# Key bias of the second cross-attention: from TensorE to GpSimd and VectorE, with the small steps of the feed-forward moved behind it

**Profile.** One profiled execution on the slowest core, in us unless ns is written; L12 is line 12 of the kernel. 1 busy time (PEld: TensorE's weight loads), 2 busy tenths in 40 slices (PEclk: granted clock), 3 DMA queues, 4 the chain that ended last, 5 costly groups with the idle time before them and its releaser, 6 DMA issues.

```text
span 602.4 us, 9296 instructions
## 1 busy us (share of the span) xinstructions
PE 530.2 (88%) x3332; PEld 302.4 (50%) x3332; DVE 452.6 (75%) x1175; ACT 263.4 (44%) x458; POOL 134.5 (22%) x101
## 2 busy tenths in 40 slices
PE   7798999999999999999999835565679999999876
PEld 5344766666666666666665501122224655555422
DVE  6689857674872467666465789999996788888785
ACT  4540365555541244244242347545422444444552
POOL 8623000000000000120000019999990100000100
PEclk9899899999998999999999975987799999999999
DMA  5100440000100000100000000000001000000001
GB/s 133 28 13 0 130 116 3 1 1 3 44 1 1 0 2 0 36 4 2 0 1 1 1 0 0 0 1 1 0 0 45 1 2 2 3 2 1 2 4 32
DMA packets 10769, 9.28 MB, mean 15 GB/s; under 512 B 2050, under 2 KB 9540, under 8 KB 10724
## 3 DMA queue, kind: packets, MB, share of 16 engines
q1 hardware_dynamic: 10724, 8.69, 5.1%
HBM read 6.98 MB, written 0.52 MB: 12 GB/s over the span
## 4 chain that ended last, share of the span: by engine, by line
PE 63%; DVE 24%; issue 6%; ACT 4%; POOL 2%; POOLq 0%; DVEq 0%; ACTq 0%
PE PS L1177 19%; PE PS L1203 9%; PE PS L734 9%; DVE PS L1746 5%; PE PS L797 5%; DVE VA L1759 4%; PE PS L782 3%; PE PS L773 3%; DVE PS L1752 2%; PE PS L471 2%; PE PS L754 2%; PE PS L807 1%; DVE SCR L1019 1%; PE PS L710 1%; DVE XN L267 1%
## 5 line engine op out<-in xcount | busy, mean ns | idle before, releaser
L1177 PE MATMUL PS<-XNT,KSA 128*128 128x512 f32 x256 | 121.2, 608 | 0.0
L964 ACT ACTIVATE E<-PS 128x512 f32<-128x512 f32 x128 | 71.2, 596 | 67.2 <-PE PS L782 41.4
L1191 DVE TENSOR_TENSOR E<-E,PS 128x512 f32<-128x512 f32 x64 | 43.9, 687 | 58.2 <-ACT E L1185 57.3
L1185 ACT ACTIVATE E<-PS 128x512 f32<-128x512 f32 x64 | 38.1, 597 | 108.6 <-PE PS L1177 108.4
L782 PE MATMUL PS<-QM,KP 32*128 32x256 f32 x512 | 81.3, 399 | 0.8 <-ACT E L964 0.8
L734 PE MATMUL PS<-KP,QP 32*128 32x256 f32 x512 | 77.2, 400 | 0.2 <-ACT QP L942 0.2
L1203 PEld LDWEIGHTS PS<-KSA,E 128*128 128x128 f32 x512 | 63.0, 194 | 17.1 <-issue 15.9
L1177 PEld LDWEIGHTS PS<-XNT,KSA 128*128 128x128 f32 x256 | 45.8, 193 | 42.4 <-issue 42.1
L1203 PE MATMUL PS<-KSA,E 128*128 128x128 f32 x512 | 63.0, 277 | 0.4 <-DVE XN L1412 0.4
L308 PE MATMUL PS<-KSA,select 128*128 128x512 bf16 x64 | 25.6, 493 | 41.4 <-ACT KSA L1643 29.6
L734 PEld LDWEIGHTS PS<-KP,QP 32*128 32x128 f32 x512 | 50.6, 184 | 20.4 <-issue 10.7
(11 more groups left out here) (285 smaller groups left out, 871.7 us busy)
## 6 DMA issues: line engine op xcount, KB each, us to landing
KSA<-in_w SPq DMA_DIRECT2D x2, 1024.0 KB, 7.0
X<-in_x SPq DMA_DIRECT2D x2, 256.0 KB, 3.1
SCR<-in_ctxT SPq DMA_DIRECT2D x1, 512.0 KB, 6.1
KP<-OT SPq DMA_DIRECT2D x16, 32.0 KB
SCR<-in_fside SPq DMA_DIRECT2D x1, 512.0 KB, 4.6
KP<-QM SPq DMA_DIRECT2D x16, 32.0 KB
out_x<-X SPq DMA_DIRECT2D x8, 64.0 KB, 1.5
wx<-in_w_x SPq DMA_DIRECT2D x1, 384.0 KB, 7.1
```

Of the source, the lines that this page charges most:

```text
L964: act.activation(slot(m, j), weight_bank(m, j), ACT.Exp).then_inc(sig("exps"), 1)
L1177: ins = pe.matmul(bank(2 * (g % 3) + o), w[:, e, c * P:(c + 1) * P], XNT[:, tokens_of(p)], start=True, stop=True)
L1185: act.activation(E6[:, 4 + g % 2, :], bank(2 * (g % 3)), ACT.Silu).then_inc(sig("silu"), 1)
L1191: dve.tensor_tensor(E6[:, g % 4, :], E6[:, 4 + g % 2, :], bank(2 * (g % 3) + 1), ALU.mult)\
```

**Starting point.**

| what | before |
|---|---|
| time, median of 3 runs | 602.03 us (601.83 to 602.42) |
| the profiled execution's own time | 604.11 us |
| its span | 602.4 us |
| TensorE matmul busy | 530.2 us, 88% |
| VectorE busy | 452.6 us, 75% |
| ScalarE busy | 263.4 us, 44% |
| GpSimd busy | 134.5 us, 22% |
| mask matmuls, L773 | 96, the first at 473.5 us, the last at 557.5 us |
| mean granted clock of TensorE | 0.952 of full speed |

**Reference program.**

```python
def _L1_xattn_ref(query, key, value, attn_mask, key_padding_mask, ...):
    q = (query @ Wq.T + bq) * SCALING
    k = key @ Wk.T + bk
    v = value @ Wv.T + bv
    q, k, v = (_split_heads(q), _split_heads(k), _split_heads(v))
    scores = jnp.einsum('bhld,bhsd->bhls', q, k)
    scores = scores + attn_mask[None, None, :, :]
    scores = jnp.where(key_padding_mask[:, None, None, :], -jnp.inf, scores)
    probs = jax.nn.softmax(scores, axis=-1)
    attn = jnp.einsum('bhls,bhsd->bhld', probs, v)
    return attn.transpose(0, 2, 1, 3).reshape(B, S, E) @ Wo.T + bo

def bitlinear(x, w, b):          # twice in the feed-forward, with an exact GELU between
    xq = act_quant(rmsnorm(x))   # scale by 127 / max|x| of the row, round, clip
    return jnp.einsum('bsd,fd->bsf', xq, weight_quant(w)) + b
```

**Patch.** The three mask matmuls (and their bf16 mask in three parts, BIASK) are gone. In quads 0 to 13 the heads at positions 1 and 2 get the key bias from VectorE in PSUM. The heads at positions 0 and 3 are copied by ScalarE from PSUM to SBUF (`loosen`), GpSimd adds the mask there, and ScalarE takes the exponential from SBUF later (`late_exps`): position 0 after the exponential of position 1, position 3 in the next round. In quads 14 and 15 VectorE adds all four, and the very last item goes to bank 0. `feed_round` is cut in two, `feed_factors` one round before `feed_quantise`; the transpose of the quantised tokens goes behind the rounds, the first `feed_hidden` behind the two last `divide`, the first GELU behind the last `rows_take`, with a one-column GELU ahead. GpSimd's bias addition to X waits for the quantised half in place of the centred one.

```diff
         W2 = KSf[:, 4096:6144].rearrange("p (e c d) -> p e c d", e=NE, c=2)
         BIASQ = KSf[:, 6144:6144 + QT * S].rearrange("p (q n) -> p q n", q=QT)
-        BIASK = KSf[:, 6144 + QT * S:6144 + QT * S + 3 * QT * S // 2].bitcast(BF16)\
-            .rearrange("p (k c n) -> p k c n", k=QT, c=3)
         VAf = VA[:, :, :, :].rearrange("p a b c -> p (a b c)")
...
         def weight_bank(m, j):
             return bank(3 + (HG * m + j) % 3)
+        LOOSE_QUADS = QUADS - 2
         def slot(m, j):
...
             return divmod(k - LAG - 5, 4) if LAG + 5 <= k < ROUNDS else (None, None)
-        def vector_bias(L, j):
-            return L == 1 and j % 2 == 1
+        def vector_bias(L, m, j):
+            return L == 1 and (m >= LOOSE_QUADS or j in (1, 2))
+        def biased_by(m, j):
+            return 2 * m + j if m < LOOSE_QUADS else 2 * LOOSE_QUADS + HG * (m - LOOSE_QUADS) + j + 1
+        LOOSE = (0, 3)
+        def pool_bias(L, m, j):
+            return L == 1 and m < LOOSE_QUADS and j in LOOSE
+        def last_item(L, m, j):
+            return L == 1 and HG * m + j == ITEMS - 1
+        def last_bank(L, m, j):
+            return bank(0) if last_item(L, m, j) else weight_bank(m, j)
+        def loose(m, j):
+            k = 2 * (m % 2) + LOOSE.index(j)
+            return VAf[:, 2 * T + k * HALF:2 * T + (k + 1) * HALF]
         def turn_bank(L, b, q):
...
                     ins = pe.transpose(bank(7)[:, q * P:(q + 1) * P], MXT[:, n % 2, q, :], ident[:, :])
                 ins.then_inc(sig("max_turned"), 1)
-            def parts_of_bias(j):
-                return L == 1 and not vector_bias(L, j)
             def shifted_bank(m, j):
...
                 if item == 2:
                     pe.wait_ge(sig("queries"), L * B + 3)
-                if item >= 3:
+                if last_item(L, m, j):
+                    pe.wait_ge(sig("maxed"), I0 + ITEMS)
+                elif item >= 3:
                     pe.wait_ge(sig("exps"), I0 + item - 2)
-                return weight_bank(m, j)
-            def bias_rows(m, j):
-                o = shifted_bank(m, j).rearrange("p (k n) -> p k n", k=QT)
-                for c in range(3):
-                    pe.matmul(o, identb[:, :], BIASK[:, :, c, :], start=(c == 0), stop=False, skip_group_check=True)
+                return last_bank(L, m, j)
             def shifted_scores(m, j):
...
                 i = head_of(j)
                 pe.wait_ge(sig("shifted"), N0 + m + 1)
-                o = weight_bank(m, j) if parts_of_bias(j) else shifted_bank(m, j)
+                o = shifted_bank(m, j)
                 for kt in range(QT):
                     t = b * S + kt * P
                     ins = pe.matmul(o[:, kt * S:(kt + 1) * S], KP[rows(i), g, t:t + P],
-                                    QM[rows(i), g, b * S:(b + 1) * S], start=not parts_of_bias(j), stop=True,
+                                    QM[rows(i), g, b * S:(b + 1) * S], start=True, stop=True,
                                     skip_group_check=True)
...
                 b, g = where(m)
                 pe.wait_ge(sig("exps"), I0 + HG * (m + 1))
+                if L == 1:
+                    pe.wait_ge(sig("late_exps"), 2 * min(m + 1, LOOSE_QUADS))
                 if m == 0:
...
                 m = k - LAG
                 for j in (first, first + 1):
-                    if 0 <= m < QUADS and parts_of_bias(j):
-                        bias_rows(m, j)
-                for j in (first, first + 1):
                     if k < QUADS:
...
                     pass_logits(pe, 0)
                 out_part(k)
-                if k == FEED_TURN:
-                    if L == 0:
-                        pass_turn(pe, 0)
-                    else:
-                        feed_turn(pe, 0)
+                if k == FEED_TURN and L == 0:
+                    pass_turn(pe, 0)
             last = B - 1
             if L == 1:
-                feed_first(pe, 0)
+                feed_turn(pe, 0)
                 for q in range(QT):
                     turn_out(last, q)
+                feed_first(pe, 0)
                 feed_first(pe, 1)
...
             def exps(m, j):
                 act.wait_ge(sig("shifted_scores"), I0 + HG * m + j + 1)
-                if vector_bias(L, j):
-                    act.wait_ge(sig("biased"), 2 * m + j // 2 + 1)
+                if vector_bias(L, m, j):
+                    act.wait_ge(sig("biased"), biased_by(m, j))
                 if m >= 2:
                     act.wait_ge(sig("weighed"), N0 + m - 1)
-                act.activation(slot(m, j), weight_bank(m, j), ACT.Exp).then_inc(sig("exps"), 1)
+                act.activation(slot(m, j), last_bank(L, m, j), ACT.Exp).then_inc(sig("exps"), 1)
+            def loosen(m, j):
+                act.wait_ge(sig("shifted_scores"), I0 + HG * m + j + 1)
+                act.activation(loose(m, j), weight_bank(m, j), ACT.Copy).then_inc(sig("exps"), 1)
+            def late_exps(m, j):
+                act.wait_ge(sig("loose_biased"), 2 * m + LOOSE.index(j) + 1)
+                if m >= 2:
+                    act.wait_ge(sig("weighed"), N0 + m - 1)
+                act.activation(slot(m, j), loose(m, j), ACT.Exp).then_inc(sig("late_exps"), 1)
             def out_take(z):
...
                 for j in range(HG):
                     if k - LAG < QUADS:
-                        exps(k - LAG, j)
+                        if pool_bias(L, k - LAG, j):
+                            loosen(k - LAG, j)
+                        else:
+                            exps(k - LAG, j)
+                    if j == 0 and k > LAG and pool_bias(L, k - LAG - 1, 3):
+                        late_exps(k - LAG - 1, 3)
+                    if j == 1 and pool_bias(L, k - LAG, 0):
+                        late_exps(k - LAG, 0)
                     if j == 1 and k == FEED_FRONT + 1:
...
                         else:
                             feed_root(act, ch)
-                if k == FEED_TURN:
-                    if L == 0:
-                        act.wait_ge(sig("router_in"), 32)
-                        pass_scalar(act, 0)
-                    else:
-                        feed_take(act, 0)
+                if k == FEED_TURN and L == 0:
+                    act.wait_ge(sig("router_in"), 32)
+                    pass_scalar(act, 0)
                 if k > LAG and (k - LAG) % 2 == 0:
...
                 pass_gates(act, 0)
                 unit_silu(act, 0)
+                rows_take(B - 1)
             else:
+                feed_take(act, 0)
+                act.activation(lnv[:, NT - 1:NT], ident[:, 0:1], ACT.Gelu)
+                rows_take(B - 1)
                 feed_gelu(act, 0)
-            rows_take(B - 1)
         def cross_vector(dve, ch, L):
...
                 if m == 0:
                     dve.wait_ge(sig("bias_in"), 16 * 4)
-                o = weight_bank(m, j)
+                o = last_bank(L, m, j)
                 dve.tensor_tensor(o, o, BIASF, ALU.add).then_inc(sig("biased"), 1)
...
                     if k < QUADS:
                         maximum(k, j)
-                    if vector_bias(L, j) and 0 <= k - LAG < QUADS:
+                    if 0 <= k - LAG < QUADS and vector_bias(L, k - LAG, j):
                         add_bias(k - LAG, j)
...
                     feed_centre(dve, ch, 0)
                 if L == 1 and k == FEED_FRONT + 1:
-                    feed_round(dve, ch, 0)
-            if L == 1:
-                feed_hidden(dve, 0)
-            else:
+                    feed_factors(dve, ch, 0)
+                if L == 1 and k == FEED_FRONT + 2:
+                    feed_quantise(dve, ch, 0)
+            if L == 0:
                 pass_shift(dve, ch, 0)
...
                 divide(B - 1, q)
             if L == 1:
+                feed_hidden(dve, 0)
                 feed_hidden(dve, 1)
...
             dve.wait_ge(sig("centred"), half + 1)
             ch.link(dve.tensor_reduce(peak[:, s], XN[:, s, :], AX, ALU.max, apply_absolute_value=True))
-        def feed_round(dve, ch, half):
+        def feed_factors(dve, ch, half):
             s = tiles_of(half)
...
             refine(dve, ch, s)
             quant_factors(dve, ch, 0, s)
+        def feed_quantise(dve, ch, half):
+            s = tiles_of(half)
             for t in range(4):
...
             feed_hidden(dve, 2)
             feed_peak(dve, 1)
-            feed_round(dve, ch, 1)
+            feed_factors(dve, ch, 1)
+            feed_quantise(dve, ch, 1)
             feed_hidden(dve, 3)
...
             def add_bias(half):
                 s = tiles_of(half)
-                pool.wait_ge(sig("centred"), half + 1)
+                pool.wait_ge(sig("q1"), half + 1)
                 x = X[:, s, :]
...
             pool.tensor_tensor(X[:, :, :], X[:, :, :], bobc.unsqueeze(1).to_broadcast([P, NT, D]), ALU.add)\
                 .then_inc(sig("x_biased"), 1)
+            for m in range(LOOSE_QUADS):
+                for j in LOOSE:
```

(10 more changed lines are left out.)

**Predicted.** The prediction took TensorE to bound the kernel, with VectorE becoming the bound after the change. Gains of 5.5 us in 14 quads, about 1 us in the last two and 1 us from rounding sum to 7.5 us: 594.5 us, range 589.5 to 599.5.

**After the run.** New time over old: 0.9965, so close to no change.

| | before | after |
|---|---|---|
| time, median of 22 runs each | 601.99 us (599.95 to 604.36) | 600.1 us (598.4 to 603.52) |
| ratio, 95% interval | | 0.9965 (0.9951 to 0.9978) |
| the profiled execution's own time, and its span | 604.11 us, 602.4 us | 599.93 us, 598.2 us |
| granted clock of TensorE, mean | 0.952 | 0.943 |

The change wins 1.9 us, a third of a per cent, where 7.5 us were forecast.

What follows compares the result with a forecast made beforehand.

Steps and rivals of the forecast that it cites:

- The gain in the first 14 quads: Second cross-attention, 14 quads: TensorE drops to about 4.1 us a quad, VectorE bounds at about 4.75; 0.4 us each, 5.5 us.
- The case against the change: Copy, GpSimd and late exponential hold ScalarE, banks come free late: 5.6 us a quad, about 605 us; chance of slower 0.08.
- GpSimd off the path: GpSimd's new mask additions, an estimated 1.2 us twice a quad, were claimed to lie off the path.
- The last two quads: VectorE has no maxima there, so its added additions fit while TensorE loses 1.3 us a quad: about 1 us won.
- The lower clock: A TensorE no longer full may get a lower granted clock, adding to the slower case; no size given.
- The small steps of the feed-forward: Rounding of the feed-forward's first half, 0.89 and 0.43 us, moves behind the last additions on the chain: 1 us won.

**Why the prediction was wrong.**

The main cause of the small gain: in the last two quads the change gives VectorE the mask of the first head too, and VectorE comes to it late, since the feed-forward's centring and factors stand ahead of it in its queue. TensorE then waits 2.25 us and again, for the last quad's exponentials, 2.24 us, and after each wait runs at a granted clock of 0.50 for some 6.5 us. With the mask of two heads put back on TensorE in the last two quads alone, and all else of the change kept, the kernel took 593.4 us instead of 600.1 us, and the granted clock stayed at 1.00 through these quads and up to 565 us.

- **The gain in the first 14 quads: right in its direction, too small by some 1.7 us, and its account of TensorE did not hold.** The prediction said that TensorE bounds, that it comes down to about 4.1 us a quad while VectorE takes over at about 4.75 us, and counted 0.4 us a quad, 5.5 us. From the first weighing to the thirteenth a quad went from (548.33 - 484.20) / 12 = 5.34 us to (538.13 - 479.73) / 12 = 4.87 us, which is 0.48 us a quad; with the first rounds the stretch up to the thirteenth weighing is 7.2 us shorter (83.01 to 75.85 us). VectorE is nearly full (9.75 of 10 us from 520 us on), but TensorE is shown busy 10.00 of 10 us, with no wait: the 1.3 us of mask matmuls a quad are gone, and half of each round's score matmuls now take 1.66 to 2.21 us in place of 1.10 us. Which of the two engines holds the other is not shown. The case against the change, a quad of 5.6 us by the detour through three engines, did not come.
- **GpSimd off the path: no cost shown in these quads, but one behind them.** Its addition takes 1275 ns, and it was busy half of the time there. The last of these additions ran into the centring of the feed-forward, where a VectorE instruction took 1.04 us in place of 0.17 us, a delay of 0.87 us on the way to the exponential that TensorE waited for.
- **The last two quads, forecast to win 1 us: the step that failed.** The argument was that VectorE has no maxima there and so has room. It has room on average, not at the moment when the first head's bank is ready: it was in 2.9 us of centring. The last three quads lost 4.8 us (12.96 to 17.77 us), and the end behind them 1.2 us. Moving the centring behind the additions, with all four masks still added by VectorE, brought 595.6 us, and the first of the two idle stretches was gone.
- **The lower clock: seen, but as a footnote to the opposite case.** The prediction named it for quads that are evenly less full, and there it never fell. It fell after two single stretches of idle time. With these filled by matmuls whose results nobody uses, and every wait left in place, the kernel took 597.2 us: of the 6.7 us that lie between the change and the kernel with TensorE's mask in the last quads, 2.9 us are the clock and 3.8 us the waits. The profiled executions split it the other way, 4.6 us and 2.9 us, so both count and the shares are rough.
- **The small steps of the feed-forward, forecast to win 1 us: neither borne out nor ruled out.** Moved alone, on the kernel before, they gave 601.4 us against 602.1 us, ratio 0.9985 (0.9964 to 1.0006), which holds both a gain of 1 us and none.

Had the last two quads kept TensorE's mask for two heads, the sum would have been 5.5 + 1 = 6.5 us; 8.7 us were measured (602.06 - 593.4). In the traces it is 7.2 us up to the thirteenth weighing, 0.4 us in the last three quads (12.96 to 12.57 us) and 1.1 us behind them (41.11 to 40.05 us).

**What to carry to other kernels.**

When work moves from the bounding engine to another, look at the rounds where that other engine has extra steps in its queue: what counts is not its share of busy time but what stands ahead of the first item that others wait for. A stretch of two microseconds in which TensorE has nothing can cost as much again, at half the clock in the work behind it: the two falls here cost 4.6 us in the profiled executions. And an engine that the profile shows as busy all the time need not have the same work as before: here its matmuls only overlapped less. So cut the trace at marks, and judge the steady rounds and the last ones each by themselves.

**What the runs showed of the hardware.**

**A VectorE instruction held by GpSimd.** The variances of the feed-forward's first half (128x4 elements) take 0.17 us in the kernel before. In the changed kernel they took 1.04 us and ended at 542.39 us; GpSimd's addition, from SBUF to SBUF, ran from 541.10 to 542.36 us. The kernel with the mask back on TensorE and the one with the idle time filled show the same 1.04 us beside the same addition. With the centring a round later, when GpSimd had nothing to do, it was 0.17 us again:

```profile
545.86 0.37 DVE L1869 BATCH_NORM_AGGREGATE mv<-st 128x2 f32<-128x6 f32 x4
546.26 0.17 DVE L1871 TENSOR_SCALAR ve<-mv 128x4 f32<-128x4 f32 x1
```

So 0.87 us of the 2.9 us of centring was the wait for GpSimd. The Trainium skill, "SBUF — State Buffer", section "Who interferes with whom", says that a tensor_scalar in a mode that uses both of VectorE's SBUF port pairs and a GpSimd instruction block each other for a whole instruction, and that whoever issued first goes on; by that rule, these rows agree, if this instruction runs in such a mode, which no run shows. The maxima and the additions in PSUM, beside which GpSimd was busy half of the time, took what they took before: 419 ns against 421 ns, and 694 ns against 696 ns.

**Idle time and the clock.** 2.25 us and 2.24 us of idle time were each followed by some 6.5 us at 0.50; 3.13 us in another kernel by a fall of under 4 us (0.57 and 0.58 in two windows of 2 us); 2.89 us in a third by none; 1.53 us, which ended at 565 us in the kernel with the mask back on TensorE, by a fall too (mean clock 0.83 from 565 to 575 us). What sets this apart stays open: each is one profiled execution, and no run varied the length of the idle time by itself.
